# Two self-attentions: scores of the next tile first, in four 64x64 tiles of TensorE, with fewer masked keys

**Trace summary.** The page is one execution under the profiler, slowest core; times in us unless marked ns, Lnnn a source line. Parts: engine busy times, 40 slices in busy tenths (PEclk is TensorE's granted clock), DMA queues, the critical chain, the costliest instruction groups (busy, mean ns, idle before and its releaser), DMA issues. The chain is left out here.

```text
span 1351.1 us, 32260 instructions
## 1 busy us (share of the span) xinstructions
PE 1206.0 (89%) x13671; PEld 1053.2 (78%) x13671; DVE 710.1 (53%) x1127; ACT 557.0 (41%) x915; POOL 435.8 (32%) x467
## 2 busy tenths in 40 slices
PE   4799999999999999999999988677699998477699
PEld 4789889899999998988998977554576777366588
DVE  5555565575475466566566432664563222564632
ACT  4455555555555555555555532225422221112300
POOL 4632332343243243233234200455153002345300
PEclk9899999999999999999999965899689999688889
DMA  6947657566665764855755530640022221332045
GB/s 195 206 95 169 142 126 151 130 148 129 148 149 109 169 148 93 187 135 118 166 123 127 107 74 1 213 197 0 1 78 74 63 63 60 104 115 101 1 166 198
DMA packets 61730, 161.43 MB, mean 119 GB/s; under 512 B 24904, under 2 KB 38296, under 8 KB 58520
## 3 DMA queue, kind: packets, MB, share of 16 engines
q1 hardware_dynamic: 58904, 154.18, 45.1%
q0 software_dynamic: 1536, 4.20, 1.0%
q10 hardware_dynamic: 1152, 1.05, 0.2%
HBM read 70.56 MB, written 9.44 MB: 59 GB/s over the span
## 5 line engine op out<-in xcount | busy, mean ns | idle before, releaser
L366 ACT ACTIVATE xa_pt<-xa_sc 128x1024 f32<-128x1024 f32 (+1 forms) x224 | 212.6, 964 | 149.7 <-PE xa_sc L558 149.7
L412 DVE TENSOR_REDUCE xa_mx<-xa_sc 128x2 f32<-128x804 f32 x256 | 243.7, 992 | 41.4 <-PE xa_sc L542 41.1
L558 PE MATMUL xa_sc<-xa_queries,xa_keys 104*128 104x128 f32 (+1 forms) x1664 | 232.4, 285 | 2.3 <-DVE xa_queries L427 1.8
L558 PEld LDWEIGHTS xa_sc<-xa_queries,xa_keys 104*128 104x128 f32 (+1 forms) x1664 | 206.6, 195 | 20.9 <-issue 8.1
L479 PE MATMUL xa_pj<-xa_ctx_hi,xa_wk 128*128 128x400 f32 (+1 forms) x512 | 157.3, 349 | 0.9 <-DVE xa_qst L440 0.9
L479 PE MATMUL xa_pj<-xa_wv,xa_ctx_hi 128*128 128x256 f32 (+1 forms) x832 | 155.3, 286 | 0.1
L542 PE MATMUL xa_sc<-xa_keys,xa_queries 96*128 96x402 f32 x512 | 138.0, 372 | 13.2 <-DMA xa_keys<-xa_kst_hi 7.6
L569 PE MATMUL xa_op<-xa_pt,xa_values 128*32 128x64 f32 x6656 | 141.1, 228 | 7.7 <-ACT xa_pt L366 3.3
L295 POOL TENSOR_TENSOR xa_ctx_lo<-xa_raw,xa_ctx_hi 128x1600 fp32r<-128x1600 f32 (+1 forms) x32 | 115.9, 3622 | 78.1 <-DVE xa_ctx_hi L405 75.4
L300 POOL TENSOR_TENSOR xa_kst_lo<-xa_wk,xa_kst_hi 128x400 fp32r<-128x400 f32 x64 | 67.2, 1051 | 226.5 <-ACT xa_kst_hi L345 226.5
L479 PEld LDWEIGHTS xa_pj<-xa_wv,xa_ctx_hi 128*128 128x128 f32 (+1 forms) x832 | 126.1, 184 | 8.0 <-issue 6.6
(11 more groups left out here) (289 smaller groups left out, 1831.2 us busy)
## 6 DMA issues: line engine op xcount, KB each, us to landing
xa_keys<-xa_kst_hi SPq DMA_DIRECT2D x256, 200.2 KB, 6.1
xa_keys<-xa_kst_lo SPq DMA_DIRECT2D x128, 200.2 KB, 5.3
xa_raw<-in_ctxT SPq DMA_DIRECT2D x15, 1601.0 KB, 9.1
gf_w<-in_gf_w SPq DMA_DIRECT2D x16, 1024.0 KB, 7.2
moe_ex<-in_moe_ex SPq DMA_DIRECT2D x8, 1088.0 KB, 15.6
xa_queries<-xa_qst SPq DMA_DIRECT2D x96, 32.0 KB, 3.8
moe_slots_in<-in_moe_zero SPq DMA_DIRECT2D x1, 2944.0 KB, 16.5
moe_xs<-moe_slots_in SPq DMA_DIRECT2D x23, 128.0 KB, 2.1
```

The lines of the kernel that those rows point to most:

```text
L366: nc.scalar.activation(PT[ptslot(step)][0:rows, 0:nt], SC[bank(step)][0:rows, 0:nt], ACT.Exp, scale=float(D0) ** -0.5).then_inc(ex_done, 1)
L412: nc.vector.tensor_reduce(mx[:, u // 2, 2 * (u % 2):2 * (u % 2) + 2], SC[bank(step)][:, :, 0:MXN], AX.X, ALU.max).then_inc(mx_done, 1)
L558: last = mm(SC[bank(step)][0:rows, kk, a * P:(a + 1) * P], KS[:, 2 * a + h, kt * P:kt * P + rows], QS[b % 2][:, 2 * a + h, :], start=True, ...
```

**Starting point.**

| what | value |
|---|---|
| time, median of 3 runs | 1349.88 us (1348.03 to 1355.55) |
| profiled execution | 1352.91 us, span 1351.1 us |
| mean granted clock of TensorE | 0.933 |
| PE, DVE, ACT, POOL busy, share of the span | 89%, 53%, 41%, 32% |
| sa: maximum (L957) of tile 0, tile 1, tile 2, tile 7 starts | 898.83, 908.46, 918.08, 953.39 us |
| sa: last add to X (L974) starts | 966.45 us |
| sb: bias add (L954) of tile 0, tile 1, tile 7 starts | 1233.36, 1240.78, 1271.27 us |
| sb: last add to X (L974) starts | 1281.45 us |
| granted clock, 904 to 912, 912 to 920, 920 to 952 us | 0.72, 0.64, 1.00 |

**Task.**

```python
x = x + _L0_xattn_ref(_layernorm(x, axis=-1), ctx_1024, ...)
x = x + _L0_attn_ref(_layernorm(x, axis=-1), ...)      # "sa": 16 heads of 16, rotary
x = x + _L0_ffn_ref(...)
x = x + _L1_xattn_ref(...)
x = x + _L1_attn_ref(_layernorm(x, axis=-1), ...)      # "sb": 8 heads of 64 (q, k) and 32 (v), bias by distance
x = x + _L1_ffn_ref(...)

def _L0_attn_ref(x, w_qkv, w_out, b_out):
    q, k, v = jnp.split(x @ w_qkv, 3, axis=-1)         # then split into heads
    q = q * cos + rotate_half(q) * sin
    k = k * cos + rotate_half(k) * sin
    attn = jax.nn.softmax(jnp.einsum('bhid,bhjd->bhij', q, k) * scale, axis=-1)
    out = jnp.einsum('bhij,bhjd->bhid', attn, v)
    return out.transpose(0, 2, 1, 3).reshape(b, n, H * hd) @ w_out + b_out

def _L1_attn_ref(x, mask, W_qk, W_v, W_out, b_out, conv):
    dots = jnp.einsum('bhid,bhjd->bhij', q, k) * SCALE
    bias = conv[:, jnp.clip(seq[None, :] - seq[:, None], -10, 10) + 10]
    attn = jax.nn.softmax(dots + bias[None], axis=-1)
    ...
```

**Change tried.** Scores: each matmul now takes 64 rows (half of the channels of a chunk) and gives the scores of 64 queries of one sequence, so that four of them (two halves of rows e, two sequences b) lie in four 64x64 tiles of TensorE. Masked copies are needed only for the heads that share 64 rows: four in sa (one by ScalarE, three by GpSimd, where it was two and six), none in sb, where the keys are read as projected. The copy `Qt` of the queries goes. The two row halves write different banks, and value, output and bias weights are reordered on the host to the new order of heads. TensorE's step becomes: scores of tile t+1, turn outputs of t-1, turn t, project t-1, weigh t. VectorE adds tile t-1 before it normalises tile t, and ScalarE copies the turned outputs of t-1 before the turned probabilities of t. The loops over tiles are written out.

```diff
--- before.py
+++ after.py
@@ -681,7 +681,7 @@
 
 
     NCH = heads * dk // P
-    HC = P // dk
+    RH = S // dk
     NP = heads // 2
     VW2 = 2 * (dv + 1)
     ctx = ExitStack()
@@ -700,14 +700,13 @@
         Vd = sb("Vd", [P, B, NP, 2, dv + 1])
         Vt = [sb(f"Vt{j}", [P, 2, NP * VW2]) for j in range(2)]
 
-        Qt = [sb(f"Qt{j}", [P, NCH, P]) for j in range(2)]
-        Km = [sb(f"Km{j}", [P, NCH, 2, HC, S]) for j in range(2)]
+        Km = [sb(f"Km{j}", [P, NCH, 2, RH, S]) for j in range(2)] if RH > 1 else None
         Sc, Pr = sb("Sc", [P, heads, S]), sb("Pr", [P, heads, S])
         PT = sb("PT", [P, NP, P])
         mxt, rs = sb("mx", [P, heads]), sb("rs", [P, heads])
         oN, oT = sb("oN", [P, heads, dv]), sb("oT", [P, 2, P])
         bank = lambda n, k=1: ctx.enter_context(nc.psum_tensor(f"{tag}_{n}", [P, k, 512], f32))
-        SC = ctx.enter_context(nc.psum_tensor(f"{tag}_SC", [P, heads, S], f32))
+        SC = bank("SC", 2)
         TP = ctx.enter_context(nc.psum_tensor(f"{tag}_TP", [P, NP, P], f32))
         OV, WP = bank("OV", 2), bank("WP")
 
@@ -732,20 +731,15 @@
         order = [(n + r, ch, g) for g in range(2) for n in "qk" for ch in range(NCH) for r in turned]
         split_order = ["q", "qr", "k", "kr"] if rope else ["q", "k"]
         nproj = len(order)
-        KMP = (HC - HC // 4) * NCH
-        EA = HC // 4
+        EA = RH // 4
+        KMP = (RH - EA) * NCH if RH > 1 else 0
         block = ctx.enter_context(nc.Block())
 
         def over_tiles(eng, step, before, after):
 
             before()
-            for t in range(2):
-                step(t, t, t > 0, True)
-            with eng.Fori(1, T // 2 - 1) as i:
-                for j in range(2):
-                    step(i * 2 + j, j, True, True)
-            for t in range(T - 2, T):
-                step(t, t % 2, True, t < T - 1)
+            for t in range(T):
+                step(t, t % 2, t > 0, t < T - 1)
             after()
 
         def projected(eng, half):
@@ -805,16 +799,20 @@
                 last.then_inc(pj, 1)
 
             def scores(t, j):
-                pe.wait_ge(q_in, t + 1)
                 if EA:
                     pe.wait_ge(km_act, t * EA + EA)
 
                 ge(pe, sub_done if conv_bias is None else bias_done, t)
-                pe.wait_ge(km_pool, t * KMP + KMP)
+                if KMP:
+                    pe.wait_ge(km_pool, t * KMP + KMP)
                 for ch in range(NCH):
-                    for b in range(2):
-                        last = mm(SC[b * S:(b + 1) * S, ch * HC:(ch + 1) * HC, :].rearrange("p h s -> p (h s)"), Qt[j][:, ch, b * S:(b + 1) * S],
-                                  Km[j][:, ch, b].rearrange("p e s -> p (e s)"), start=True, stop=True, tile_position=(0, b * S))
+                    for e in range(2):
+                        rows_ = slice(e * S, (e + 1) * S)
+                        for b in range(2):
+                            tok = slice(t * P + b * S, t * P + (b + 1) * S)
+                            keys = Km[j][rows_, ch, b].rearrange("p r s -> p (r s)") if Km else KTt[rows_, ch, tok]
+                            last = mm(SC[b * S:(b + 1) * S, e, ch * RH * S:(ch + 1) * RH * S], QT[rows_, ch, tok], keys,
+                                      start=True, stop=True, tile_position=(e * S, b * S))
                 last.then_inc(s_full, 1)
 
             def turn(t):
@@ -853,18 +851,18 @@
                 last.then_inc(y_full, 1)
 
             def step(t, j, behind, ahead):
+                if ahead:
+                    scores(t + 1, 1 - j)
+                if behind:
+                    turn_out(t - 1)
                 turn(t)
                 if behind:
-                    turn_out(t - 1)
-                if ahead:
-                    scores(t + 1, 1 - j)
+                    project(t - 1)
                 weigh(t, j)
-                if behind:
-                    project(t - 1)
 
             def before():
 
-                pe.wait_ge(pj_free, nproj + T)
+                projected(pe, 2)
                 scores(0, 0)
 
             def after():
@@ -884,24 +882,23 @@
             add_bias(nc, pool, X, bias, w_in, loaded, bias_added)
 
             def place(t, j):
-                tok = bass.ds(t * P, P)
+                tok = slice(t * P, (t + 1) * P)
 
                 ge(pool, s_full, t - 1)
-                nc.gpsimd.tensor_copy(Qt[j][:], QT[:, :, tok]).then_inc(q_in, 1)
-                for e in range(EA, HC):
+                for r in range(EA, RH):
 
                     for ch in range(NCH):
-                        nc.gpsimd.tensor_tensor(Km[j][:, ch, :, e, :], KTt[:, ch, tok].rearrange("p (b s) -> p b s", b=2),
-                                                mask[:, e:e + 1].unsqueeze(1).to_broadcast([P, 2, S]),
+                        nc.gpsimd.tensor_tensor(Km[j][:, ch, :, r, :], KTt[:, ch, tok].rearrange("p (b s) -> p b s", b=2),
+                                                mask[:, r:r + 1].unsqueeze(1).to_broadcast([P, 2, S]),
                                                 ALU.mult).then_inc(km_pool, 1)
 
-            projected(pool, 1)
-            for t in range(2):
-                place(t, t)
-            projected(pool, 2)
-            with pool.Fori(1, T // 2) as i:
-                for j in range(2):
-                    place(i * 2 + j, j)
+            if Km:
+                projected(pool, 1)
+                for t in range(2):
+                    place(t, t)
+                projected(pool, 2)
+                for t in range(2, T):
+                    place(t, t % 2)
 
         @block.vector
         def _(dve):
@@ -949,14 +946,16 @@
                 dve.wait_ge(s_full, t + 1)
 
                 ge(dve, exp_done, t)
-                src = SC
+                src = SC[:].rearrange("p e n -> p (e n)")[:, 0:heads * S].rearrange("p (h s) -> p h s", s=S)
                 if conv_bias is not None:
-                    nc.vector.scalar_tensor_tensor(Sc[:], SC[:], float(dk) ** -0.5, CB[:], ALU.mult, ALU.add).then_inc(bias_done, 1)
+                    halves = lambda a: a[:].rearrange("p (e h) s -> p e (h s)", e=2)
+                    nc.vector.scalar_tensor_tensor(halves(Sc), SC[:, :, 0:heads * S // 2], float(dk) ** -0.5, halves(CB),
+                                                   ALU.mult, ALU.add).then_inc(bias_done, 1)
                     dve.wait_ge(bias_done, t + 1)
-                    src = Sc
-                nc.vector.tensor_reduce(mxt[:], src[:], AX.X, ALU.max).then_inc(mx_done, 1)
+                    src = Sc[:]
+                nc.vector.tensor_reduce(mxt[:], src, AX.X, ALU.max).then_inc(mx_done, 1)
                 dve.wait_ge(mx_done, t + 1)
-                nc.vector.tensor_tensor(Sc[:], src[:], mxt[:].unsqueeze(2).to_broadcast([P, heads, S]), ALU.subtract).then_inc(sub_done, 1)
+                nc.vector.tensor_tensor(Sc[:], src, mxt[:].unsqueeze(2).to_broadcast([P, heads, S]), ALU.subtract).then_inc(sub_done, 1)
 
             def normalise(t):
                 dve.wait_ge(o_full, t + 1)
@@ -1014,12 +1013,12 @@
                 nc.scalar.activation(oT[:], OV[:, 1, 0:2 * P].rearrange("p (k n) -> p k n", k=2), ACT.Copy).then_inc(ot_ev, 1)
 
             def step(t, j, behind, ahead):
-                turned_in(t)
                 if behind:
                     turned_out(t - 1)
+                turned_in(t)
                 if ahead:
                     exps(t + 1)
-                    if not (isinstance(t, int) and t == T - 2):
+                    if t < T - 2:
                         place(t + 2, j)
 
             for k in range(CH):
@@ -1804,6 +1802,12 @@
     p_ = np.arange(D)
     relaid = (8 * (p_ // P) + 2 * (p_ % 4) + p_ % P // S) * D0 + p_ % S // 4
     w_q, w_k, w_v = np.split(i["L0_attn_w_qkv"], 3, axis=1)
+
+    def by_row_tile(heads, dk, w, axis):
+
+        parts = w.shape[:axis] + (heads * dk // P, 2, S // dk, -1) + w.shape[axis + 1:]
+        return np.ascontiguousarray(np.moveaxis(w.reshape(parts), axis + 1, axis)).reshape(w.shape)
+
     turn = (np.arange(H0)[:, None] * D0 + np.concatenate([np.arange(1, D0, 2), np.arange(0, D0, 2)])).ravel()
     qk = i["L1_attn_W_qk"]
 
```

More of the change, by code:

```diff
@@ L665, in add_bias @@
         nc.gpsimd.tensor_tensor(X[:, t], X[:, t], row[:], ALU.add).then_inc(added, 1)
-ATTENTION_SEMS = ("ln_hi", "ln_lo", "w_hi", "w_lo", "pj", "pj_free", "rot", "ones0", "ones1", "bias_added", "q_in", "km_pool", "km_act", "v_in",
+ATTENTION_SEMS = ("ln_hi", "ln_lo", "w_hi", "w_lo", "pj", "pj_free", "rot", "ones0", "ones1", "bias_added", "km_pool", "km_act", "v_in",
                   "s_full", "t_full", "o_full", "ot_full", "y_full", "mx", "sub", "exp", "t_ev", "rcp", "norm", "ot_ev", "y_ev", "stats")
@@ L718, in self_attention @@
         ones = [sems[f"ones{e}"] for e in range(2)]
-        q_in, km_pool, km_act, v_in = [sems[n] for n in ("q_in", "km_pool", "km_act", "v_in")]
+        km_pool, km_act, v_in = [sems[n] for n in ("km_pool", "km_act", "v_in")]
```

(25 more changed lines are left out.)

**Effect.** New time over old: 0.9841, so faster.

The changed kernel takes 1329.32 us (median of 4 runs, 1325.04 to 1332.67), where the kernel before took 1348.95 us (median of 4) beside it: a ratio of 0.9841, with a 95% interval of 0.9804 to 0.9877. Two later comparisons on other chips gave 0.9844 (0.982 to 0.9869) and 0.9841 (0.9799 to 0.9883). The forecast was 1329 us. The profiled execution took 1330.97 us, its span 1329.2 us.

The account below looks back on a forecast made before the run. A ring of waits, not an engine, was taken to bound both attentions. Gains of 10 us in the sa tiles, 1.5 at sa's end and 9 in sb sum to 20.5, giving 1329 us, with 1321 to 1339 in 8 of 10 cases.

Parts of the forecast that it names:

- its terms: Gains summed to 20.5 us: 10 in the sa tiles, 1.5 at the end of sa, 9 in sb.
- no engine bounds the tiles, but a ring does: Both attentions before: PE busy 46.21 of 67 us in sa, 30.29 of 46 in sb; waits make a tile about 7.0.
- the new scores would wait for ScalarE's copy of the values and its masked key: In sa, after the exponential: copy 0.64 us and one masked key about 0.45 come before the next scores.
- this ring: New sa ring: 1.06 + 0.64 + 0.45 + 1.0 + 1.23 + 1.23 and about 0.4 of handovers, 6.0 us.
- the scores in sa would halve to about 1.0 us: PE's scores in sa: from 1.94 to about 1.0 us, by four matmuls side by side instead of two.
- The rival: Matmuls with 64 rows do not overlap and the clock halves for most of both stages: about 1362 us; slower given 0.03.
- the half-clock stretch of the second and third tile: Sa tiles 1 and 2: if it goes, seven intervals fall from 54.6 to 43 us; 10 us off taken.
- the case that the stretch stays: Sa's seven intervals, 54.6 us before, take 46 us with the half-clock stretch of tiles 1 and 2 still there.
- the end of sa would gain 1 to 2 us: Sa's last tiles: projecting tile 6 no longer stands between weighing and turning out tile 7, 1 to 2 us off.
- the work of the engines would bound the tile at about 4.1 us: Sb: PE 3.8 and VectorE 3.4 us a tile, near 4.1 with handovers; seven intervals from 37.9 to 29 us.
- One mis-sized term: Scores in sb: to stay near 1.1 us, with twice the instructions at half the columns.

**Why the prediction was right: two rings, one of them moved to ScalarE.**

The main cause of the 20 us is that each attention was a ring of waits between engines and the change shortened both rings: a steady tile of the first attention (sa) went from 7.0 to 5.81 us and one of the second (sb) from 5.0 to 3.78. From the first to the last tile sa lost 10.7 us and sb 10.8. The sa tail (from the last tile's maximum to the last add) lost 2.0 more, by the clock and not by the change, and everything else together gave 1.6 back in the two profiled executions. The forecast's total came out to the microsecond, and that is partly luck: its terms were 10, 1.5 and 9 us, against 10.7, 2.0 and 10.8.

**That no engine bounds the tiles, but a ring does: right, and shown in sa.** Moving one 0.49 us masked key from ScalarE to GpSimd in the changed kernel took the sa interval from 5.81 to 4.60 us and the sa stage from 54.95 to 46.25 us, although GpSimd then worked more (2.91 us a tile instead of 2.19). The whole took 1322.8 us, a ratio to the kernel before of 0.9752, where the changed kernel has 0.9841. A bound by TensorE's or VectorE's work would not have moved.

**That in sa the new scores would wait for ScalarE's copy of the values and its masked key: right.** The forecast summed this ring to 6.0 us; it measured 5.81. TensorE waited 1.15 us ahead of the scores for that key, and with the key moved to GpSimd the wait was gone. Beside the ring through the exponential stands one that the forecast did not name, through turning, ScalarE's copy of the turned probabilities and weighing, which reaches ScalarE's copy of the values within 0.1 us of it. A faster exponential alone would therefore have gained little, by this reading of the trace. With the key moved, the scores start straight behind the weighing, so that TensorE's own list with that one copy sets the 4.60 us.

**That the scores in sa would halve to about 1.0 us: right,** 1.09 from 1.94, so the four 64x64 tiles do work side by side: there are eight matmuls over 256 keys each where there were four over 512, and with only two at a time they would have kept near the old 1.94. The rival, that matmuls with 64 rows do not overlap, fell with it. The Trainium skill, "TensorEngine Tiling (Array Packing)", section "Gotcha 1: PSUM Pressure", says that different row tiles write to different PSUM banks; the change gives each row half a bank of its own, and no run here put both into one.

**That the half-clock stretch of the second and third tile might go, 10 us taken for either case: the sum fitted, 10.7, in part by luck.** For the case that the stretch stays the forecast had 46 us, 8.6 off, and it stayed. The granted clock was 0.50 from 904 to 912 us and 0.69 from 912 to 920, and these intervals took 8.25 and 7.31 us. What the forecast hadn't seen is that the first interval nearly halves in any case (9.63 to 5.04), since the scores of the second tile no longer stand behind the exponential and the turning of the first. The kernel with the new order alone has the same 5.04, and the changed kernel with the old order 8.95.

**That the end of sa would gain 1 to 2 us because projecting tile 6 no longer stands between weighing and turning out tile 7: the number fitted by luck, the step failed.** The tail went from 13.06 to 11.10 us, but the kernel before ran the last steps at half the clock. Here are its last weighing and its two last projections, and then the same ones in the changed kernel with the old order of all three lists, in an execution that kept the clock of 1.00:

```profile
959.37 1.93 PE L835 MATMUL sa_OV<-sa_Vt,sa_PT 128*64 128x34 f32 x32 [0.99 <-ACT sa_PT L1008]
961.23 2.07 PE L852 MATMUL sa_WP<-sa_w_o,sa_oT 128*128 128x256 f32 x4
...
964.29 2.05 PE L852 MATMUL sa_WP<-sa_w_o,sa_oT 128*128 128x256 f32 x4 [0.56 <-ACT sa_oT L1014]
```

```profile
953.37 1.13 PE L833 MATMUL sa_OV<-sa_Vt,sa_PT 128*64 128x34 f32 x32 [0.99 <-ACT sa_PT L1007]
954.43 1.13 PE L850 MATMUL sa_WP<-sa_w_o,sa_oT 128*128 128x256 f32 x4
...
956.37 1.10 PE L850 MATMUL sa_WP<-sa_w_o,sa_oT 128*128 128x256 f32 x4 [0.57 <-ACT sa_oT L1013]
```

The tail of this second kernel takes 10.19 us, less than the 11.10 of the changed one at the same clock. The projection of tile 6 runs beside the normalising of tile 7 there, and turning out starts 0.57 us after the normalising starts, as it does in the changed kernel. The new order makes the tail longer: TensorE turns out tile 6 before it turns tile 7, and waits 0.90 us for its normalising. The sb tail shows the same, at a clock of 1.00 from the last maximum to the last add 8.96 us in a kernel with the new order and 7.37 in one with the old.

**That in sb the work of the engines would bound the tile at about 4.1 us, 9 us off in all: the size near, the mechanism only in part.** It measured 3.78 and 10.8 us. One mis-sized term is the scores: expected to stay near 1.1 us because the instructions double, they took 0.69. TensorE was busy 27.92 us over the sb tiles where the forecast divided the 30.29 of the kernel before, and its five steps of a tile now come to 3.5 us, as VectorE's seven do. But no engine's work closes the tile. A ring does, which the new order makes and the forecast did not have: VectorE normalises tile t-1 (1240.89 us), TensorE turns it out (1241.46), ScalarE copies it, TensorE projects it (1242.44), VectorE waits 0.29 us, adds it (1243.65), takes statistics and only then normalises tile t (1244.67), 3.78 us after the last one. The scores are not in that ring. With the old scores (1.04 us) and all masked keys TensorE's steps come to 3.8 us, and the new order alone still gave 3.78.

**What the forecast left out: how the parts share the gain.** On one chip, with the kernel before at 1353.42 us, the changed kernel took 1331.15 us, the one with the old order of all three lists 1337.82, and the one with nothing but the new order 1336.94. So each half alone gives about 16 us and both 22. On another chip, with the kernel before at 1354.19 us, the two halves took 1335.24 and 1336.06 us, 19 and 18 less. The steady tiles say why:

| tile, us | before | new order alone | new scores and keys alone | both |
|---|---|---|---|---|
| sa | 7.0 | 7.10 | 6.09 | 5.81 |
| sb | 5.0 | 3.78 | 4.48 | 3.78 |

The two middle columns come from kernels with their loops written out; the 1336.94 us are of a kernel that kept them. In sa the order gains nothing in the steady tiles as long as two masked keys (0.89 us) and scores of 1.94 us lie in the new ring; its gain is in the first three intervals, 19.1 us where they took 26.4, and part of that is clock (1.00 against 0.72 and 0.64). In sb the order does all that counts over eight tiles. The missing key work adds nothing to it, though GpSimd, with all keys to write, needed 3.87 us a tile without a rest and started that stretch 2.3 us ahead.

**The fit of the lists.** With TensorE's list alone put back, VectorE's and ScalarE's left new, the kernel took 1347.62 us, 19 us over the changed kernel on its chip, where putting all three back cost 6.7 us on another. VectorE then adds before it normalises, TensorE turns out before it makes scores, and so the scores wait for the add: 4.91 us a tile in sb instead of 4.48. In sa the steady tile is 6.09 us in both, and the tail is longer, 14.75 us for 11.76 and 10.19. From the first maximum to the last add both stages together take 5.7 to 9.2 us more than in the two executions with all three lists old; the rest of the 12.6 us stays open.

**Open.** The written-out loops alone gave a ratio of 0.9952 (0.993 to 0.9973) on the kernel before, about 6 us, for which the forecast had nothing. The sa tiles took the same time, 66.95 against 67.62 us, and of the 2.8 us less in sb 2.1 lay in a tail at full clock. With the new order and the old scores the times show no worth of that size (a ratio of 0.9871 without and 0.9882 with the loops, on different chips), but the traces show a small one: the seven intervals took 47.53 us in sa and 27.36 in sb without the loops, and 49.71 and 28.76 with them, of which 1.3 in sa is one stretch at the lower clock. What the loops are worth in the changed kernel was not measured.

**What to carry to other kernels.**

When an instruction is moved out of a ring of waits, write down the new ring with every engine's list in order, since what takes its place is often a small copy that had been hidden; here it was 0.66 + 0.49 us on ScalarE, and moving the second part alone shortened the stage from 54.95 to 46.25 us. Two shortenings of the same kernel overlap, so measure each alone and both. Reorder the lists of all engines together: one list in the old order beside two in the new cost 19 of the 22 us of gain. Compare the start or the tail of a stage only at the same granted clock: here 2.0 us of a tail looked like the change's, and were the clock's.

**What the runs showed of the hardware that was not expected.**

VectorE's subtraction in sb has both inputs in SBUF and took 0.69 us whenever GpSimd was idle, but mostly 0.80 to 0.95 us while GpSimd wrote masked keys. The view of the tile `sb_Sc` (instructions with the shortest, median and longest ns) in the kernel before, and then in the changed kernel, where GpSimd does nothing in sb:

```profile
L954 DVE SCALAR_TENSOR_TENSOR sb_Sc<-sb_SC,sb_CB x8: 691/692/693, 1233.4 to 1271.3; 128x512 f32<-128x512 f32 x8
L959 DVE TENSOR_TENSOR sb_Sc<-sb_Sc,sb_mx x8: 691/845/947, 1234.8 to 1272.7; 128x512 f32<-128x512 f32 x8
```

```profile
L958 DVE TENSOR_TENSOR sb_Sc<-sb_Sc,sb_mx x8: 691/691/693, 1223.1 to 1250.2; 128x512 f32<-128x512 f32 x8
```

The bias add, with one input in PSUM, kept its 0.69 us beside the same GpSimd work, and so did sa's subtraction from PSUM, at 1.22. The Trainium skill, "GPSIMD Engine Reference", section "1. Specifications", says that GpSimd shares its SBUF interfaces with VectorE and contends with VectorE instructions that have two SBUF inputs; the trace agrees, at 0.15 to 0.26 us on top of 0.69 in all six such cases of the kernel before. In the kernel with the new order alone, six subtractions beside GpSimd took 0.69 to 0.89 us, two of them 0.69 and 0.72, so not every overlap costs.

The second surprise is the clock at the start of sa. Windows over 904 to 912 us, TensorE's busy us and granted clock, in the changed kernel and then in the one with the new order but the old scores:

```profile
904.00:912.00 8.00, 4.80 (x49) 0.50 0.00 0
```

```profile
904.00:912.00 8.00, 4.84 (x52) 1.00 0.01 2
```

The lower of the two levels, 1.2 GHz, was granted in the kernel with the shorter scores, and the higher, 2.4 GHz, in the other; the second interval took 8.25 us in the one and 6.99 in the other. It was no accident of one execution: a second execution of the changed kernel again had 0.50 in that stretch and 8.26 us, and one with the new order, the old scores and the hardware loops again had 1.00 and 6.99 us. What decides between them was not tested.
